# Nine edge tiles on SyncE's queue instead of six, with longer register loads and another order of loads

## What was changed

SyncE takes nine steps (59, 101, ... 395) instead of six, loads 32 row numbers into registers at a time instead of eight, and begins with the list; the first part of the own rows follows the fetches of the first tile, and the later stages' weights follow the last tile.

```diff
-LONE = range(79, STEPS, 60)
+LONE = range(59, STEPS - SB, 42)
+LOADS = 32
...
     def _(sp):
-        load_dense_weights(nc, sp, weights_in, io, wts)
-        sp.wait_ge(start, 3)
         own = io["table"].rearrange("(j p) n -> p j n", p=P)[:, :, 0:D]
-        sp.dma_start(vself[:, 0:LATE, :], own[:, 0:LATE, :]).then_inc(weights_in, 16)
...
-            for p in range(0, P, 8):
+            for p in range(0, P, LOADS):
                 _, nodes = nc.values_load_multi_w_load_instructions(
-                    loneI[i:i + 1, p:p + 8], engines=[mybir.EngineType.SP], min_val=0, max_val=N - 1,
+                    loneI[i:i + 1, p:p + LOADS], engines=[mybir.EngineType.SP], min_val=0, max_val=N - 1,
                     skip_runtime_bounds_check_because="indices of nodes")
                 for o, node in enumerate(nodes):
                     sp.dma_start(lone[p + o:p + o + 1, i % 2, :], io["table"][bass.ds(node, 1), :]).then_inc(lone_in, 16)
+            if i == 0:
+                sp.wait_ge(start, 3)
+                sp.dma_start(vself[:, 0:LATE, :], own[:, 0:LATE, :]).then_inc(weights_in, 16)
             sp.wait_ge(lone_in, 16 * P * (i + 1))
             sp.wait_ge(home_done, (b - RING) * SB + s // G * G + G)
             sp.dma_start(rows[b % RING][:, s, 0:ROW], lone[:, i % 2, :]).then_inc(lone_placed, 16)
+        load_dense_weights(nc, sp, weights_in, io, wts)
         sp.wait_ge(home_done, LONE[-1] + 1)
```

## The computation

```python
s = einsum('nhc,nhc->nh', Qh, Kh) / sqrt(HEAD_DIM)     # 8 heads of 32
src, dst = concat(edges, self loops)
alpha = leaky_relu(s[src] + s[dst], 0.2)
m = segment_max(alpha, dst); e = exp(alpha - m[dst])
a = e / segment_sum(e, dst)[dst]
attn = segment_sum(Vh[src] * a[:, :, None], dst)       # then Wo, batch norm, FFN, experts
```

## Where the time went without the edit

| what | us |
|---|---|
| time, median of 3 runs | 1082.82 (1080.29 to 1085.16) |
| the profiled execution's own time | 1080.23 |
| its span in the profile | 1078.5 |
| GpSimd's gathers of the edge stage, first and last start | 109.7 and 625.1 |
| last sum of a step on PE (line 1009) | ends at about 658 |
| GpSimd's gathers: busy, idle ahead of them | 391.6, 133.6 |
| SyncE: first weight load, own rows, list written to DRAM | 108.91, 128.98, 129.39 |
| SyncE: list read back, first row fetched | 149.34, 154.73 |
| SyncE: sixth tile copied to its slot, last own rows | 569.43, 620.07 |

### Its profile

The page is one execution under the profiler, slowest core; times in us unless marked ns, Lnnn a source line. Parts: engine busy times, 40 slices in busy tenths (PEclk is TensorE's granted clock), DMA queues, the critical chain, the costliest instruction groups (busy, mean ns, idle before and its releaser), DMA issues. The chain is left out here.

```text
span 1078.5 us, 17237 instructions
## 1 busy us (share of the span) xinstructions
PE 796.3 (74%) x3650; PEld 509.5 (47%) x3650; DVE 690.0 (64%) x1805; ACT 512.7 (48%) x1267; POOL 535.0 (50%) x574
## 2 busy tenths in 40 slices
PE   3998348657878776877777773879977439999960
PEld 1565224334544444444444442434445228888850
DVE  6566549758989888887787887951238552222227
ACT  3432767546777665766666630212226224444430
POOL 0111777777777777777777712200000025777740
PEclk9999559979899999999898997989988759999995
DMA  5011784444444444444444410072002112222229
GB/s 178 25 50 48 184 180 111 110 117 109 118 109 109 119 109 114 115 113 114 114 109 113 110 46 1 0 249 75 0 1 79 44 30 74 93 94 93 88 66 350
DMA packets 64712, 106.76 MB, mean 99 GB/s; under 512 B 17935, under 2 KB 46122, under 8 KB 64618
## 3 DMA queue, kind: packets, MB, share of 16 engines
q0 software_dynamic: 24864, 69.61, 23.6%
q1 hardware_dynamic: 38886, 36.12, 10.4%
q10 hardware_dynamic: 868, 0.00, 0.0%
HBM read 87.94 MB, written 16.94 MB: 97 GB/s over the span
## 5 line engine op out<-in xcount | busy, mean ns | idle before, releaser
L603 POOL DMA_INDIRECT steps_rows<-node_table,plan_step_srcI x410 | 391.6, 955 | 133.6 <-issue 120.8
L1009 PE MATMUL steps_psHome<-steps_rows,steps_hotHome 128*128 128x272 f32 x832 | 296.3, 465 | 70.3 <-DVE edges_home L795 43.1
L795 DVE TENSOR_TENSOR edges_home<-edges_home,steps_psHome 128x272 f32 x416 | 179.8, 432 | 88.6 <-PE steps_psHome L1009 60.4
L1009 PEld LDWEIGHTS steps_psHome<-steps_rows,steps_hotHome 128*128 128x128 f32 x832 | 145.8, 209 | 156.1 <-DVE edges_home L795 95.7
L668 ACT ACTIVATE steps_away<-plan_iota,plan_negRel 128x128 bf16<-128x128 f32 x416 | 131.9, 389 | 0.0
L874 DVE TENSOR_TENSOR steps_rows<-steps_rows,steps_psExp 128x1024 f32<-128x1024 f32 x104 | 126.2, 1214 | 0.3 <-ACT steps_psExp L697 0.3
L1840 POOL DMA_INDIRECT experts_xg<-x_rows,dense_gatherI x54 | 61.2, 1133 | 94.5 <-POOLq L2028 78.3
L705 ACT CAST steps_hotHome<-steps_hot 128x512 f32<-128x512 bf16 x104 | 64.2, 617 | 63.3 <-PE steps_psHome L1009 63.3
L1846 POOL DMA_INDIRECT expert_rows<-experts_zo,dense_scatterI x54 | 53.4, 989 | 36.1 <-DVE experts_zo L1905 28.8
L691 ACT COPY steps_hotT<-steps_psHot 128x512 bf16<-128x512 bf16 x104 | 55.7, 586 | 27.6 <-PE steps_psHot L966 27.6
L254 PE MATMUL project_psQKV<-nodes_wqkv,project_xnT_ring 128*128 128x512 f32 (+1 forms) x200 | 68.6, 486 | 0.0
(11 more groups left out here) (330 smaller groups left out, 1265.8 us busy)
## 6 DMA issues: line engine op xcount, KB each, us to landing
edges_x_rows<-node_table SPq DMA_DIRECT2D x768, 1.0 KB
steps_rows<-node_table,plan_step_srcI POOLq DMA_INDIRECT x410
experts_z<-expert_rows SPq DMA_DIRECT2D x12, 512.0 KB, 8.2
node_table<-project_qkv SPq DMA_DIRECT2D x25, 132.0 KB, 1.7
edges_x_rows<-in_x_dram SPq DMA_DIRECT2D x1, 3072.0 KB
dense_xN<-in_x_dram SPq DMA_DIRECT2D x1, 3072.0 KB
dense_ew<-in_L_ffn_expert_w_dram SPq DMA_DIRECT2D x4, 768.0 KB
x_rows<-route_x SPq DMA_DIRECT2D x6, 512.0 KB, 2.9
```

The costliest lines, as they stand in the source:

```text
L603: pool.indirect_dma_start(rows[b % RING][:, s, 0:ROW], None, io["table"], bass.IndirectOffsetOnAxis(plan["srcI"][:, b * SB + s:b * SB + s ...
L795: nc.vector.tensor_tensor(h, h, psHome[(k * SB + s) % BANKS][:, 0:HOME], ALU.add).then_inc(home_added, 1)
L1009: nc.tensor.matmul(psHome[(k * SB + s) % BANKS][:, 0:HOME], hotHome[:, s // G % 2, s % G, :], rows[k][:, s, :], start=True, stop=True).the ...
```

## A guess before measuring

The prediction took SyncE's row fetches to bound the edge stage: cycles of about 60.5 us against GpSimd's 51 put the ninth tile near 669 us, its scores' copy being at 608.09 before; about +60 us gives 1143 us, range 1105 to 1200.

## Timing with the edit

Slower: a run takes 8.9% more time than it did.

The changed kernel takes 1178.55 us (median, 1176.93 to 1180.73), against 1082.13 us for the kernel before in the same comparison: a ratio of 1.0889, interval 1.0858 to 1.0921. It is slower by 96 us. The profiled execution took 1180.73 us, with a span of 1179.0.

A forecast was written before the change was run, and what follows sets the result against it.

The forecast's parts named there:

- GpSimd's gathers pace the stage as long as the lone tiles come in time: Edge stage: one gather each 1.25 us, never held up; three more tiles taken off are worth 3.8 us if SyncE delivers.
- SyncE would not keep up at 42 steps: Edge stage: SyncE's cycle of about 60.5 us against GpSimd's 51 us between lone tiles, 9 us behind per tile.
- the weights at the end and the list at the start cost nothing: SyncE's queue: late weights fall in its idle time; reading the list first starts fetches near 124 us instead of 154.73.
- the size of a cycle: SyncE, one lone tile to the next: about 57 us for the tile plus 3.4 us around it, about 60.5 us.
- the old 3.4 us around it: SyncE's time in a cycle outside a tile's row fetches, 3.4 us, added to about 57 us.
- A smaller term: Own rows on SyncE's queue: taken as no longer ahead of the first fetches, with no cost given for them.
- the estimated 124: Start of SyncE's first row fetches in us, from the list's earlier issue and own rows no longer ahead; 154.73 before.
- The way to the other side: Loads of 32 shorten fetch spacing from 0.41 to 0.36 us, cycle fits 51 us, 1079 us; faster given 0.07.

## Afterwards

### Why the prediction was right, and which of its sizes were off

The main cause of the 96 us: SyncE cannot fetch nine tiles in the time that GpSimd needs for the rest. It takes 64 us from one lone tile to the next, 54 of them the issue of 128 transfers of one row each and most of the rest the loads of their row numbers, while GpSimd needs 41 x 1.25 = 51 us for the 41 gathers between two lone tiles. The batch of the second tile still started when it did before (259.84 us, and 260.38); from there the difference of some 13 us is paid seven times, and the batch that holds the ninth started 102 us later (710.13 us, and 608.09). Seven times 13 us is 91 of it. For the rest, the kernel before crossed the same batches in 347.7 us, some 50 us for each cycle; it was then making up a wait of 14.8 us for its own first tile.

- That GpSimd's gathers pace the stage as long as the lone tiles come in time was right. With only half of the rows of each lone tile fetched the kernel took 1079.25 us, 0.9948 of the time before, and GpSimd's gathers, first to last, took 3.6 us less; the prediction had 3.8 us for three gathers fewer.
- That SyncE would not keep up at 42 steps was right, and so was the reason, the cost of issuing the fetches. With half of the fetches and their loads left out, and nothing else changed, the loss is gone. With seven tiles 54 steps apart, where 53 gathers take 66 us and SyncE's cycle still 64, the kernel took 1082.01 us, 0.9989 of the time before. With nine tiles but the old loads of eight, where a cycle is 69 us, it took 1248.1 us in its one run.
- That the weights at the end and the list at the start cost nothing was right: with six tiles at the old places and all else of the change kept the kernel took 1082.39 us, 0.999 of the time before. With the nine tiles the weights are issued beside the last batches, and the stretch from the copy of the ninth tile's scores to the last sum took 48.5 us, and 50 before.
- The step that missed is the size of a cycle. The prediction put it at 60.5 us: 57 for a tile, with loads of 32 at "1 to 2 us each", and the old 3.4 us around it. Measured were 59.7 and, over the seven cycles after the first, 4.7 on average. The loads, from the lines of the two kernels (before, and then after; ns min/median/max):

```profile
L622 SPq TENSOR_LOAD <-steps_lone_srcI x96: 691/786/1374, 153.8 to 563.9; - x96
```

```profile
L620 SPq TENSOR_LOAD <-steps_lone_srcI x36: 2027/2132/2686, 125.9 to 691.3; - x36
```

A load of 32 takes 2.13 us, 2.7 times as long as one of eight: sixteen loads of eight are 12.6 us a tile, four of 32 are 8.5. SyncE's timeline of the changed kernel, the first 32 fetches of the third tile and then the first nine of the next 32, shows the load standing between them:

```profile
260.88 13.27 SPq L624 DMA_DIRECT2D edges_x_rows<-node_table  x32
276.53 3.53 SPq L624 DMA_DIRECT2D edges_x_rows<-node_table  x9
```

Thirty-two fetches take 13.27 us, 0.42 us from one to the next, as the prediction had it (0.41). Then 2.4 us pass until the next one. The first load of a tile falls between its predecessor's copy and its own first fetch, which is why that stretch grew as well, from 1.98 us (222.85 to 224.83) to 3.24 us (321.64 to 324.88). The prediction had counted all 16 loads of eight inside the 66.69 us of the row fetches, where only 15 stand, and had let the 3.4 us around a tile stay as they were.
- A smaller term was put at nothing: the own rows behind the fetches of the first tile. The copy of that tile, right behind them on the queue, kept SyncE for 4.48 us, and the first cycle took 68.1 us.
- The eight cycles from the first fetch of the first tile to that of the ninth took 518.9 us (128.11 to 647.01) instead of 8 x 60.5 = 484, 35 us more. The first fetch came at 128.1 us instead of the estimated 124, 4 us more, and the ninth tile took 63 us to the copy of its scores instead of 61. That is 41 us: the batch of the ninth tile started at 710 us instead of 669, 102 us later than before and not 61. The misses all go the same way. The prediction added about 60 us to the time; the medians differ by 96 us, the two traces by 100.5.
- The way to the other side that the prediction named, a spacing of 0.36 us between fetches, was not there: it stayed at 0.42. By the prediction's own terms it would not have been enough, either: 128 x 0.36 = 46.1 us, and with 4.5 for the loads and 3.4 around them 54 us, over the 51.

On this the Trainium skill, "DMA: Bandwidth & Descriptors", section "Latency and other measured facts", gives a register load a floor of about 600 ns; the shortest load of eight here, 691 ns, lies just above it. The Trainium skill, "Runtime: NRT & Kernel Launch", section "Instruction fetch mechanics", states about 200 ns for each register even in bulk, of the loads that the runtime adds, by the same page from HBM; by the two medians above a further number costs (2132 - 786) / 24 = 56 ns here, where the list lies in SBUF, and the measurement decides.

### What to carry to other kernels

When work is moved from the engine that paces a stage to a helper, compare two cycles before anything else: how long the helper needs for one item, everything included, and how long the pacing engine needs for the work between two items. If the helper's cycle is longer, the difference is paid again for each item, however little the helper's total seems beside the stage; if it fits, the helper is free, and here the gain was still only the 1.25 us of each gather. A single late item is another matter: with seven tiles a wait of 11.6 us for the first of them, and with six one of 14.8, left the time where it was. Take the helper's cycle from a stretch in which it waited for nothing, and split it into what repeats for every row and what a larger batch spreads: here 54 of 64 us were per row. Of the 8.5 us of loads, too, most goes with the rows: by a straight line through the two sizes measured, 128 numbers at 56 ns are 7.2 us, and only some 1.4 us would be left for still larger loads to spread. That is an estimate; by it no size of load would bring the cycle under 51 us.

### What the runs showed of the hardware

- Loads of registers on SyncE cost 0.79 us for eight numbers and 2.13 us for 32: by a straight line through the two, an estimate, about 0.34 us each and 56 ns for each number. Going from eight to 32 took a tile's fetches from 65.9 to 59.7 us, and made the load that stands ahead of its first fetch 1.3 us longer.
- A transfer whose row is in a register follows the one before it after 0.42 us, though the issuing instruction itself takes 0.225; 128 of them are 54 us, where one indirect DMA of GpSimd for 128 rows comes every 1.25 us. The Trainium skill, "DMA: Bandwidth & Descriptors", section "Issuing engine by pattern", gives indirect transfers to GpSimd; these numbers agree with that choice.
- The copy of the first tile, issued right behind the 2.8 MB of own rows on the same queue, kept SyncE for 4.48 us, where the other copies took 0.48; issued 10 us after them, as in the run with half of the rows, it took 0.53. With six tiles it was issued 2.6 us behind them and kept SyncE for 2.83 us.
